# Relative-position products head by head, pair 0's rows placed by engines, and the loads of the attention pairs reordered

## The chip, the cores and the metric

One Trainium2 chip, all eight of its cores, each with one image of the batch and no traffic between them. The metric is the device time of the slowest core, in microseconds (us), the median of several runs. One more execution was profiled; all rows below are of its slowest core, core 4.

## The reference

Two layers in a row, each `x = x + attention(groupnorm(x))` on an image of 32 x 32 = 1024 positions with 192 channels, in float32:

```python
qkv = x @ qkv_w + qkv_b                      # 12 heads of 16 channels; layer 1 adds low-rank adapters to qkv_w
attn = (q * SCALE) @ k.T                     # 1024 x 1024 per head
rel_h = einsum('bhwc,hkc->bhwk', q, Rh)      # Rh[a, b] = rel_pos_h[a - b + 31]
rel_w = einsum('bhwc,wkc->bhwk', q, Rw)
attn = softmax(attn + rel_h[..., :, None] + rel_w[..., None, :])
out = (attn @ v) @ proj_w + proj_b
```

The group norm has 32 groups of 6 channels.

## The kernel before

Every core holds its image with channels in the partitions (two chunks of 96) and positions in the columns. Each layer runs in two stages.

**First stage: products with the weights and the tables.** After the norm, PE makes q and k (L511) for three quads of four heads each; ScalarE (L695) takes each result into a high part and DVE (L813) the rest, into `q_both` and `late` (`k_both`). Then come the products of q with the relative tables, 16 units of four lines (L546): units 0 to 7 are h (a line is a row of the image), 8 to 15 are w (a line is a column), for which POOL has turned q (L460). Each unit fills one of eight PSUM banks; ScalarE copies the high part (L700), DVE subtracts it for the low part (L819). h goes to `probs_ring`, w to `split` (`w_parts`). In a w unit, one product per line has all four heads in its 128 weight columns, with the heads in the fastest place, so head h stands in partitions h, h + 4, h + 8 and so on. Last come the v products, four units of eight instructions on PE (L557), each added to its bias by DVE (L830).

**Second stage: attention by pairs of heads.** Six pairs, each of eight steps, 48 steps in all. The positions' terms are part of the score product itself: the operand `q[i]` (one buffer for even pairs, one for odd) holds in 128 partitions q twice, its w rows (`COLUMNS`, 64 partitions) and its h rows (`MAIN` on, 16 partitions, four variants); `k[i]` holds k and a fixed one-hot pattern. A step has two score units (one per head, two products each, L564) into a ring of three PSUM buffers, ScalarE's exponential of each (L725) into a ring of three probability buffers, and eight instructions of value products (L574), four blocks of 32 weight columns side by side. PE's order is written out by hand: the scores of step n + 1, then the values of step n. DVE's `spread` (L837) copies the first variant of q, q and w rows, to the three others, and `normalise` (L843 to L862) ends a pair.

**How the operands get into `q[i]` and `k[i]`.** Pair 0 and pair 1 are loaded from SBUF to SBUF where they can be, and the rest goes through DRAM: POOL stores h in three parts (L464, `h_stored[2]`, `[1]`, `[0]` in this order), then w (L469), q and k (L472, L473), and SyncE loads each later pair from there. A semaphore `operands[i]` counts the loads; PE (in `ahead`) and DVE (in `spread`) wait for a pair's sum, `operand_loads(p)`. SyncE's order in a layer: q of pairs 0 and 1, k of pairs 0 and 1, h rows of pair 0 (L414, after the eighth rel unit), after the last rel unit the columns (w rows) of pair 0 and pair 1 (L388; one of pair 0's two is on ScalarE's queue), h rows of pair 1 (after `h_stored[0]`), and then one pair at a time, each after all value products of the pair that had the buffer. POOL holds its store of w until pair 0's operands are all there:

```python
    pool.wait_ge(S.rel_lo, REL_UNITS)
    pool.wait_ge(S.operands[0], 16 * operand_loads(0))
```

The first step of a layer on PE waits for the v additions before its third score unit; ScalarE's step n waits for `h_stored[2 - n]` for n below 3, as the probability buffers hold h until then.

## Time and profile before

| | us |
|---|---|
| median of 3 runs | 328.46 (328.14 to 330.72) |
| the profiled execution, its own time | 328.98 |
| span of its slowest core (core 4) | 327.2 |
| spans of the other cores | 323.4 to 326.6 |
| mean granted TensorE clock, core 4 | 0.973 |

The span is the time from a core's first instruction to its last; the execution's own time holds what lies around it too. In the rows, L numbers are lines of the kernel before, an operation is written `out<-in`, xN is a count of instructions, and brackets hold how long the engine was idle before and what ended that. PE is TensorE's product, PEld its weight load, SPq, ACTq and POOLq are DMA issues of an engine. One float32 product is two instructions on PE. q0 is POOL's DMA queue, q1 SyncE's, q10 ScalarE's.

### The profile page before, as it was taken

How to read it: one execution, taken by the hardware profiler on the slowest of the kernel's cores; microseconds unless marked ns; L12 is line 12 of the kernel's file. 1: busy time of each engine (PE TensorE's matmuls, PEld its weight loads, DVE VectorE, ACT ScalarE, POOL GpSimd, SP SyncE). 2: the span in 40 equal slices, each digit the busy share in tenths (PEclk: the TensorE clock that was granted, in tenths of full speed). 3: DMA queues.
4: the chain of work that ended last, by engine and by line, in shares of the span. 5: the costliest groups of instructions: out<-in, count | busy, mean ns of one | idle time of the engine just before them, and what ended most of it. 6: DMA issues, size and time to landing. Idle time of an engine off the chain costs nothing.

```text
span 327.2 us, 4349 instructions; the slowest of 8 cores (323.4 to 327.2 us)
## 1 busy us (share of the span) xinstructions
PE 300.3 (92%) x1665; PEld 154.9 (47%) x1665; DVE 175.5 (54%) x333; ACT 235.9 (72%) x273; POOL 35.4 (11%) x45
## 2 busy tenths in 40 slices
PE   2699967999999999999999996699999999999992
PEld 1589953344433344343358996333344343334420
DVE  1799644064394909291469964433455464728070
ACT  1278524889699999999428852499999989999911
POOL 5307206200000000000000720400000000000000
PEclk9999995999999999999999999699999999999997
DMA  6409898977154553500000989792717171720003
GB/s 157 95 23 135 209 339 227 293 207 188 35 109 117 101 126 80 144 2 1 0 3 0 148 193 372 198 367 95 178 31 185 38 187 40 171 55 2 0 0 104
DMA packets 12635, 40.52 MB, mean 124 GB/s; under 512 B 2664, under 2 KB 3544, under 8 KB 11584
## 3 DMA queue, kind: packets, MB, share of 16 engines
q1 hardware_dynamic: 9216, 24.14, 34.9%
q0 software_dynamic: 3120, 15.44, 14.0%
q10 hardware_dynamic: 272, 0.60, 0.7%
q8 instruction: 14, 0.23, 0.3%
q14 instruction: 13, 0.11, 0.1%
HBM read 18.41 MB, written 15.47 MB: 104 GB/s over the span
## 4 chain that ended last, share of the span: by engine, by line
PE 84%; DMA 8%; DVE 3%; SPq 1%; ACT 1%; issue 1%
PE scores L564 34%; PE acc L574 29%; PE scores L546 7%; DMA q<-split 6%; PE scores L511 5%; DMA v_bias<-in_L_v_bias 3%; PE scores L482 2%; PE acc L546 2%; PE scores L581 2%; DVE late L862 1%; PE acc L581 1%; PE acc L336 1%; DVE recips L850 1%; PE acc L640 1%; SPq L916 1%
## 5 line engine op out<-in xcount | busy, mean ns | idle before, releaser
L725 ACT ACTIVATE probs_ring<-scores 128x1024 f32<-128x1024 f32 x192 | 185.8, 1023 | 37.9 <-PE scores L564 37.8
L564 PE MATMUL scores<-q,k 128*128 128x512 f32 x384 | 117.6, 430 | 10.7 <-DMA q<-split 10.7
L564 PEld LDWEIGHTS scores<-q,k 128*128 128x128 f32 x384 | 67.0, 194 | 98.3 <-issue 46.4
L574 PE MATMUL acc<-probs_ring,v 128*32 128x512 f32 x768 | 102.8, 609 | 0.0
L837 DVE CAST q<-q 112x2048 fp32r<-112x2048 f32 x36 | 42.0, 1222 | 77.3 <-DMA q<-scratch_h 68.2
L862 DVE TENSOR_TENSOR late<-acc,inverses 32x512 f32<-32x512 f32 (+1 forms) x48 | 33.0, 687 | 1.5
L574 PEld LDWEIGHTS acc<-probs_ring,v 128*32 128x32 f32 x768 | 15.4, 108 | 36.7 <-issue 31.9
L460 POOL CAST q<-q_both 128x512 fp32r<-128x512 f32 x12 | 12.2, 1074 | 136.2 <-DVE q_both L813 136.2
L843 DVE STREAM_TRANSPOSE turned<-acc 128x512 f32<-128x512 f32 x12 | 8.6, 716 | 29.1 <-PE acc L574 28.9
L511 PE MATMUL scores<-split 96*128 96x512 f32 x72 | 18.7, 420 | 0.0
L482 PE MATMUL scores<-averages 96*96 96x192 f32 x48 | 12.2, 412 | 4.5 <-DMA averages<-in_averages 4.5
L511 PEld LDWEIGHTS scores<-split 96*128 96x128 f32 x72 | 14.5, 204 | 3.5 <-DVE split L802 0.4
L850 DVE RECIPROCAL recips<-turned 32x16 f32<-32x16 f32 x48 | 11.8, 245 | 1.5
L482 PEld LDWEIGHTS scores<-averages 96*96 96x96 f32 x48 | 9.3, 207 | 5.7 <-DMA averages<-in_averages 4.5
L735 ACT ACTIVATE x<-acc 96x512 f32<-96x512 f32 x2 | 1.2, 592 | 14.0 <-DVE stats L1076 7.5
L546 PE MATMUL scores<-q_both,table_h 128*128 128x96 f32 x96 | 11.0, 275 | 0.0
L546 PE MATMUL scores<-q,table_w 128*128 128x96 f32 x96 | 11.0, 275 | 0.0
L546 PEld LDWEIGHTS scores<-q,table_w 128*128 128x128 f32 x96 | 10.9, 192 | 0.0
L546 PEld LDWEIGHTS scores<-q_both,table_h 128*128 128x128 f32 x96 | 10.9, 192 | 0.0
L581 PE MATMUL scores<-late,proj_w 128*96 128x512 f32 (+1 forms) x24 | 10.4, 617 | 0.0
L683 ACT ACTIVATE std<-acc,eps 96x2 f32<-96x2 f32 x2 | 0.5, 258 | 13.2 <-PE acc L495 13.2
L695 ACT ACTIVATE q_both<-scores,qk_bias 64x512 fp32r<-64x512 f32 x12 | 8.2, 683 | 2.4 <-PE scores L511 2.2
(91 smaller groups left out, 211.5 us busy)
## 6 DMA issues: line engine op xcount, KB each, us to landing
scratch_h<-probs_ring POOLq DMA_DIRECT2D x6, 1024.0 KB, 10.2
q<-scratch_h SPq DMA_DIRECT2D x20, 256.0 KB
scratch_w<-split POOLq DMA_DIRECT2D x4, 1024.0 KB, 9.8
q<-scratch_w SPq DMA_DIRECT2D x8, 512.0 KB
k<-scratch_k SPq DMA_DIRECT2D x24, 128.0 KB
scratch_q<-q_both POOLq DMA_DIRECT2D x2, 1024.0 KB, 13.8
scratch_k<-late POOLq DMA_DIRECT2D x2, 1024.0 KB, 15.0
q<-scratch_q SPq DMA_DIRECT2D x8, 256.0 KB
```

The costliest lines, as they stand in the source:

```text
L460: nc.gpsimd.tensor_copy(turned, lines).then_inc(S.q_turned, 1)
L482: nc.tensor.matmul(t.banks[NC2 * NHALF - 1][0:CH, 0:2 * CH], t.averages[:, 0, :], t.averages[:].rearrange("p a c -> p (a c)"), start=True, ...
L511: last = nc.tensor.matmul(t.banks[u], (t.w_hi, t.w_lo)[w_part][:, c, bass.ts(tile, 128)], (t.x_hi, t.x_lo)[x_part][:, c, half(n)], start=( ...
L546: last = nc.tensor.matmul(dst, table, window(is_w, line), start=(i == 0), stop=(i == REL_LINES - 1), skip_group_check=True)
L564: last = nc.tensor.matmul(dst[:, half(n)], t.k[p % 2][:, e, bass.ts(s, 128)], t.q[p % 2][:, e, s // COLBLOCKS, half(n)], start=True, stop= ...
L574: last = nc.tensor.matmul(t.acc[p % 2][head_block(n, e), :], t.v[:, 2 * p + e, s, :], probs[:, e, half(n)], start=(s == 0), stop=(s == KTI ...
L581: return nc.tensor.matmul(dst, proj_w[rows, c, CH * oc:CH * (oc + 1)], t.heads[rows, c, queries], start=start, stop=stop)
L725: nc.scalar.activation(t.probs[n % P_RING][:, e, :], score_buffer(t, m)[:], ACT.Exp, bias=-SHIFT).then_inc(S.exp_done, 1)
L837: nc.vector.tensor_copy(t.q[p % 2][0:MAIN, :, v, :], t.q[p % 2][0:MAIN, :, 0, :].bitcast(F32)).then_inc(S.spread, 1)
L843: nc.vector.transpose(t.turned[:], acc[:]).then_inc(S.sums_turned, 1)
L850: nc.vector.reciprocal(t.recips[block, :], sums).then_inc(S.inverted, 1)
L862: nc.vector.tensor_tensor(t.heads[first:first + rows, chunk, half(n)], acc[block, :], t.inverses[block, :], ALU.mult).then_inc(S.behind_se ...
```

## The change

- **w products.** `table_w` is laid out head first, and a w line becomes four products with 32 weight columns each, one per head, into partitions 32h to 32h + 31. The w rows of one head are now 32 adjoining partitions. The columns of `scratch["w"]` follow that.
- **Pair 0's w rows** are no longer loaded by DMA. ScalarE copies the high part and DVE the low part, each in four copies (two heads, two halves of the columns), two after rel unit 12 and two after unit 16 (`HALF_W`), counted by the new semaphore `w_placed`. The two DMAs of pair 0's columns are gone (pair 0: 7 loads); pair 1's columns are four DMAs of one head and part each (11 loads).
- **v products.** Two units run right behind the w products, in banks 6 and 7; unit 2 stands behind score units 0 and 1 of pair 0, unit 3 behind score unit 2. The wait for all v additions moves ahead of the first value products. DVE makes pair 0's first spread between v units 1 and 2.
- **Probability buffers.** The ring has four; the third is `x_or_probs`, which holds the normed x for the v products until then. ScalarE's step 2 waits for the v products and step 3 for `h_stored[0]`.
- **SyncE's order.** q and k of pair 1 are loaded after `h_stored[1]` instead of behind pair 0's. A later pair's loads begin with its h rows, then w, q, k, and start when the last scores of the pair before the last buffer user are done (`s_done`) instead of its value products (`pv_done`).
- **POOL** stores w after the last rel unit without waiting for pair 0's operands.

```diff
 S_RING = 3
-P_RING = 3
+P_RING = 4
 REL_LINES = 4
...
 V_UNITS = KTILES // 2
+V_BANKS = (6, 7, 6, 7)
+HALF_W = (3 * REL_UNITS // 4, REL_UNITS)
 LINE = QUADS * SIDE
...
-    return sum(9 if m < 2 else 8 for m in range(p % 2, p + 1, 2))
+    return sum({0: 7, 1: 11}.get(m, 8) for m in range(p % 2, p + 1, 2))
...
         self.split = sb("split", [128, 2 * QUADS, N], F32R)
-        self.x_whole = sb("x_whole", [CH, NC2, N])
+        self.x_or_probs = sb("x_or_probs", [128, NC2, N])
         self.w = sb("w", [CH, NC2, 3 * C])
...
-        self.probs = [self.probs_ring[:, P_RING - 1 - i] for i in range(P_RING)]
+        self.probs = [self.probs_ring[:, 2], self.probs_ring[:, 1], self.x_or_probs[:], self.probs_ring[:, 0]]
+        self.x_whole = self.x_or_probs[0:CH]
         self.centred = self.probs[0][0:CH]
...
         nc.vector.tensor_tensor(t.table_h[:, :, e], rows, head.broadcast_to((128, HSPAN, VARIANTS, HALVES)), ALU.mult)
-    last = nc.vector.tensor_tensor(t.table_w[:], t.table_rows[:, 1, :].unsqueeze(2).broadcast_to((128, SPAN, HEADS4)),
-                                   t.own_head[:].unsqueeze(1).broadcast_to((128, SPAN, HEADS4)), ALU.mult)
+    head = t.own_head[:].rearrange("p (e g) -> p g e", g=HALVES).unsqueeze(3)
+    rows = t.table_rows[:, 1, :].unsqueeze(1).unsqueeze(1)
+    last = nc.vector.tensor_tensor(t.table_w[:].rearrange("p (g e) o -> p g e o", g=HALVES), rows.broadcast_to((128, HALVES, EACH, SPAN)),
+                                   head.broadcast_to((128, HALVES, EACH, SPAN)), ALU.mult)
     last.then_inc(W.table_set, 1)
...
-def place_columns(eng, t, S, p, parts):
-
-    for part in parts:
-        at = COLUMNS + SIDE * part
-        eng.dma_start(t.q[p][at:at + SIDE, :, 0, :].bitcast(F32), t.w_parts[part][p % 2:128:HALVES, 0, :].bitcast(F32)
-                      ).then_inc(S.operands[p], 16)
+def columns_of(t, p, e, part):
+
+    at, source = COLUMNS + SIDE * part, SIDE * (EACH * (p % 2) + e)
+    return t.q[p][at:at + SIDE, e, 0, :], t.w_parts[part][source:source + SIDE, 0, :].bitcast(F32)
+
+
+def half_columns(t, g, e, part):
+
+    return (a.rearrange("p (v g n) -> p v g n", v=VARIANTS, g=COLBLOCKS)[:, :, g] for a in columns_of(t, 0, e, part))
...
     def place_stored(p, i):
+        place_rows(p, i)
+        sp.wait_ge(S.w_stored, 32)
+        sp.dma_start(t.q[i][COLUMNS:AGAIN, :, 0, :].bitcast(F32), scratch["w"][:, p % 2, :, p // 2 - 1]).then_inc(S.operands[i], 16)
         sp.wait_ge(S.q_stored, 16)
...
         place_k(p, i)
-        sp.wait_ge(S.w_stored, 32)
-        sp.dma_start(t.q[i][COLUMNS:AGAIN, :, 0, :].bitcast(F32), scratch["w"][:, :, p % 2, p // 2 - 1]).then_inc(S.operands[i], 16)
-        place_rows(p, i)
...
     sp.wait_ge(S.qk_lo, splits_until("q", 0))
-    for p in range(2):
-        place_q(p, p)
+    place_q(0, 0)
     sp.wait_ge(S.qk_lo, splits_until("k", 0))
-    for p in range(2):
-        place_k(p, p)
+    place_k(0, 0)
     sp.wait_ge(S.rel_lo, REL_UNITS // 2)
     place_rows(0, 0)
+    sp.wait_ge(S.h_stored[1], 16)
+    place_q(1, 1)
+    place_k(1, 1)
     sp.wait_ge(S.rel_lo, REL_UNITS)
-    place_columns(sp, t, S, 0, (0,))
-    place_columns(sp, t, S, 1, (0, 1))
+    for part in range(2):
+        for e in range(EACH):
+            dst, src = columns_of(t, 1, e, part)
+            sp.dma_start(dst.bitcast(F32), src).then_inc(S.operands[1], 16)
     place_rows(1, 1)
...
         if 1 <= p < PAIRS - 1:
-            sp.wait_ge(S.pv_done, KTILES * p)
+            sp.wait_ge(S.s_done, 2 * KTILES * p)
             place_stored(p + 1, (p + 1) % 2)
...
     pool.wait_ge(S.rel_lo, REL_UNITS)
-    pool.wait_ge(S.operands[0], 16 * operand_loads(0))
     for part in range(2):
-        pool.dma_start(scratch["w"][SIDE * part:SIDE * (part + 1)].rearrange("o e g u n -> (o e g) u n"), t.w_parts[part][:, 1:QUADS].bitcast(F32)
-                       ).then_inc(S.w_stored, 16)
+        pool.dma_start(scratch["w"][SIDE * part:SIDE * (part + 1)].rearrange("o g e u n -> (g e) o (u n)"),
+                       t.w_parts[part][:, 1:QUADS].bitcast(F32).rearrange("p u n -> p (u n)")).then_inc(S.w_stored, 16)
     pool.wait_ge(S.qk_lo, 2 * QK_UNITS)
...
             if is_w:
-                table = t.table_w[:, SIDE - 1 - line:2 * SIDE - 1 - line].rearrange("p o h -> p (o h)")
-                dst = bank[:, bass.ts(i, LINE)].rearrange("p (u n) -> p u n", u=QUADS)
+                for h in range(HEADS4):
+                    table = t.table_w[:, h, SIDE - 1 - line:2 * SIDE - 1 - line]
+                    dst = bank[bass.ts(h, SIDE), bass.ts(i, LINE)].rearrange("p (u n) -> p u n", u=QUADS)
+                    last = nc.tensor.matmul(dst, table, window(is_w, line),
+                                            start=(i == 0), stop=(i == REL_LINES - 1), skip_group_check=True)
             else:
...
                 dst = bank.rearrange("p (u g r c) -> p u g r c", u=QUADS, g=COLBLOCKS, r=REL_LINES)[:, :, :, i]
-            last = nc.tensor.matmul(dst, table, window(is_w, line),
-                                    start=(i == 0), stop=(i == REL_LINES - 1), skip_group_check=True)
+                last = nc.tensor.matmul(dst, table, window(is_w, line),
+                                        start=(i == 0), stop=(i == REL_LINES - 1), skip_group_check=True)
         last.then_inc(S.rel_done, 1)
...
-    for u in range(V_UNITS):
-        unit = QK_UNITS + REL_UNITS + u
-        pe.wait_ge(S.rel_lo, REL_UNITS + u - 7)
+    def value_products(u):
+        if u < V_UNITS // 2:
+            pe.wait_ge(S.rel_lo, REL_UNITS - len(t.banks) + u + 1)
+        else:
+            pe.wait_ge(S.v_taken, u - V_UNITS // 2 + 1)
         pe.wait_ge(S.x_whole, NC2)
...
             for c in range(NC2):
-                last = nc.tensor.matmul(t.banks[unit % len(t.banks)][:, C * s:C * (s + 1)], t.x_whole[:, c, bass.ts(2 * u + s, 128)],
+                last = nc.tensor.matmul(t.banks[V_BANKS[u]][:, C * s:C * (s + 1)], t.x_whole[:, c, bass.ts(2 * u + s, 128)],
                                         t.w[:, c, 2 * C:3 * C], start=(c == 0), stop=(c == NC2 - 1))
         last.then_inc(S.v_done, 1)
-    pe.wait_ge(S.rel_lo, REL_UNITS)
...
-    pe.wait_ge(G.late_loaded, LATE_LOADS)
+    for u in range(V_UNITS // 2):
+        value_products(u)
+    pe.wait_ge(S.rel_lo, REL_UNITS)
+    pe.wait_ge(S.w_placed, 2 * EACH * COLBLOCKS)
     if exact:
+        for u in range(V_UNITS // 2, V_UNITS):
+            value_products(u)
+        pe.wait_ge(G.late_loaded, LATE_LOADS)
         pe.wait_ge(S.v_taken, V_UNITS)
...
-    def ahead(n):
-        p, s = divmod(n, KTILES)
-        for e in range(2):
-            m = 2 * n + e
+    def ahead(first, count):
+        for m in range(first, min(first + count, 2 * STEPS)):
+            p, u = divmod(m, 2 * KTILES)
+            s, e = divmod(u, 2)
             if s == 0 and e == 0:
...
                 pe.wait_ge(S.exp_done, m - S_RING + 1)
-            elif m == S_RING - 1:
-                pe.wait_ge(S.v_taken, V_UNITS)
             score_unit(p, e, s, score_buffer(t, m), True)
+        return first + count
...
-    ahead(0)
+    begun = ahead(0, 2)
+    value_products(2)
+    begun = ahead(begun, 1)
+    value_products(3)
+    pe.wait_ge(G.late_loaded, LATE_LOADS)
     for n in range(STEPS):
         p, s = divmod(n, KTILES)
-        if n + 1 < STEPS:
-            ahead(n + 1)
+        begun = ahead(begun, 2 * n + 4 - begun)
+        if n == 0:
+            pe.wait_ge(S.v_taken, V_UNITS)
         if n == STEPS - 2:
...
         nc.scalar.activation(high, src, ACT.Copy).then_inc(S.rel_hi, 1)
-
-    act.wait_ge(S.rel_lo, REL_UNITS)
-    place_columns(act, t, S, 0, (1,))
+        if u + 1 in HALF_W:
+            act.wait_ge(S.rel_hi, u + 1)
+            for e in range(EACH):
+                dst, src = half_columns(t, HALF_W.index(u + 1), e, 0)
+                nc.scalar.activation(dst, src, ACT.Copy).then_inc(S.w_placed, 1)
+
     nc.scalar.activation(t.warm[:], t.eps[:], ACT.Exp)
...
                 act.wait_ge(S.pv_done, n - P_RING + 1)
+            elif n == 2:
+                act.wait_ge(S.v_done, V_UNITS)
             else:
-                act.wait_ge(S.h_stored[QUADS - 1 - n], 16)
+                act.wait_ge(S.h_stored[(2, 1, None, 0)[n]], 16)
         for e in range(2):
...
         nc.vector.tensor_tensor(low, src, high.bitcast(F32), ALU.subtract).then_inc(S.rel_lo, 1)
+        if u + 1 in HALF_W:
+            dve.wait_ge(S.rel_lo, u + 1)
+            for e in range(EACH):
+                dst, src = half_columns(t, HALF_W.index(u + 1), e, 1)
+                nc.vector.tensor_copy(dst, src).then_inc(S.w_placed, 1)
+
+    def spread(p, variants):
+
+        dve.wait_ge(S.operands[p % 2], 16 * operand_loads(p))
+        if p == 0:
+            dve.wait_ge(S.w_placed, 2 * EACH * COLBLOCKS)
+        for v in variants:
+            nc.vector.tensor_copy(t.q[p % 2][0:MAIN, :, v, :], t.q[p % 2][0:MAIN, :, 0, :].bitcast(F32)).then_inc(S.spread, 1)
+
     dve.wait_ge(G.ones_set, 2)
     for u in range(V_UNITS):
-        bank = t.banks[(QK_UNITS + REL_UNITS + u) % len(t.banks)]
+        bank = t.banks[V_BANKS[u]]
         dve.wait_ge(S.v_done, u + 1)
...
         last.then_inc(S.v_taken, 1)
-
-    def spread(p):
-
-        dve.wait_ge(S.operands[p % 2], 16 * operand_loads(p))
-        for v in range(1, VARIANTS):
-            nc.vector.tensor_copy(t.q[p % 2][0:MAIN, :, v, :], t.q[p % 2][0:MAIN, :, 0, :].bitcast(F32)).then_inc(S.spread, 1)
-
+        if u == 1:
+            spread(0, (1,))
     def normalise(p):
...
```

## Rows read from the trace of the kernel before

**Rows 1.** The page, the granted TensorE clock in 40 slices, in tenths.

```profile
PEclk9999995999999999999999999699999999999997
```

**Rows 2.** The chain in order of time, both layers: start us, us, what.

```profile
41.79 9.33 DMA q<-split
...
51.25 3.75 PE scores L564 x8
...
55.00 1.86 PE acc L574 x8
...
113.63 1.00 PE acc L574 x8
114.62 1.12 PE scores L564 x4
...
207.13 3.75 PE scores L564 x8
...
210.88 0.99 PE acc L574 x8
```

**Rows 3.** The timeline of PE, layer 0: start us, us, engine, line, operation.

```profile
35.11 5.52 PE L546 MATMUL scores<-q,table_w 128*128 128x96 f32 x48
...
40.47 2.79 PE L557 MATMUL acc<-w,x_whole 96*128 96x192 f32 x16
...
60.22 0.16 PEld L574 LDWEIGHTS acc<-probs_ring,v 128*32 128x32 f32 x8 [0.37 <-issue]
```

**Rows 4.** The same timeline, the other engines and queues.

```profile
34.63 1.38 SPq L414 DMA_DIRECT2D q<-probs_ring  x2
...
34.92 2.14 POOL L464 DMA_DIRECT2D scratch_h<-probs_ring  x3 [3.58 <-DVE probs_ring L819]
...
40.67 0.49 ACT L700 ACTIVATE split<-scores 128x384 fp32r<-128x384 f32 x1 [0.40 <-PE scores L546]
...
41.20 0.56 DVE L819 TENSOR_TENSOR split<-scores,split 128x384 fp32r<-128x384 f32 x1 [0.34 <-ACT split L700]
...
51.67 2.03 POOL L469 DMA_DIRECT2D scratch_w<-split  x2 [14.61 <-DMA q<-split]
...
52.60 2.15 SPq L414 DMA_DIRECT2D q<-scratch_h  x2
```

**Rows 5.** The timeline where pair 1 begins, DVE and PE, layers 0 and 1.

```profile
66.52 3.50 DVE L837 CAST q<-q 112x2048 fp32r<-112x2048 f32 x3 [11.80 <-DMA q<-scratch_h]
...
69.70 1.19 PE L564 MATMUL scores<-q,k 128*128 128x512 f32 x4
...
218.01 3.50 DVE L837 CAST q<-q 112x2048 fp32r<-112x2048 f32 x3 [7.26 <-DMA q<-scratch_h]
...
224.53 1.20 PE L564 MATMUL scores<-q,k 128*128 128x512 f32 x4
```

**Rows 6.** DMA queues, 37 to 44, then 44 to 46 us; landing of the h stores.

```profile
q1 hardware_dynamic: 128, 0.46, 20.0%
...
q1 hardware_dynamic: 2, 0.01, 1.0%
...
DMA to landing us min/median/max: 8.4/10.3/16.2
```

**Rows 7.** DMA queues, windows 25 to 36, 46 to 52, 57 to 66, 209 to 218.

```profile
q1 hardware_dynamic: 484, 1.33, 94.8%
...
q1 hardware_dynamic: 233, 0.77, 56.5%
q0 software_dynamic: 103, 0.36, 19.8%
q10 hardware_dynamic: 80, 0.26, 17.7%
...
q0 software_dynamic: 290, 2.18, 85.6%
...
q0 software_dynamic: 334, 2.52, 81.4%
```

## What the change will do to the time, predicted from these rows

> **What bounds the kernel now.** I read the page first: TensorE (PE) is busy in nine tenths of nearly every slice, and its clock is full except around two slices and at the end [rows 1]. Then the chain of waits in order of time [rows 2]. In the attention part it alternates between four score products in 1.12 us and one step of value products in 1.00 us, so a step costs 2.12 us of PE, and it is PE all the way: the loads of pairs 1 to 5 and DVE end none of its steps, ScalarE hardly any time. The chain leaves PE in one place per layer: ahead of pair 0's first score it goes over the DMA `q<-split`, the columns of pair 0 (9.33 us of it in layer 0). Layer 1 repeats layer 0 155.9 us later (first scores at 207.13 and 51.25), so I work in layer 0's times and give layer 1's where they differ.
>
> Inside that gap [rows 3]: the w products run on PE to 40.6, then the v products, 2.79 us for two of their four units, so to about 45.9; after that PE has nothing until 51.25. Its clock falls to the lower level (1.2 GHz) over that pause: the first eight score products take 3.75 us and the first value step 1.86 instead of 1.00 [rows 2], and the page shows the dip in both layers [rows 1]. Value step 0 ends at 56.86, in layer 1 at 211.88.
>
> **What the change takes off the start.** Three things must now be there for the first score.
> 1. The w rows placed by ScalarE and DVE. Today their last unit ends at 41.16 and 41.76 [rows 4]. Four copies of 32x512 go on each engine, two of them behind the last unit. One on ScalarE is bounded by its 0.49 us for 384 elements [rows 4], so 0.5 to 0.7; on DVE by the spread (3.50 us for three casts of 2048, [rows 5]), so 0.3 to 0.5. Two of each run side by side and DVE begins later: ready at 42.4 to 42.9 if the w products keep their pace, about 41.6 if these are quicker.
> 2. The w products head by head: 32 lines x 4 heads with 32 weight columns each, in place of 32 lines with 128. A line is two passes, and 48 passes take 5.52 us, so 0.11 us a pass and 0.22 a line. Products of v with twice the moving columns (192) take 2.79/16 = 0.17 a pass, so at 96 columns it isn't the columns that set 0.11, but the weight load [rows 3]. The nearest rows for 32-column weights are the value products: eight weight loads fall within 0.16 us and eight products with 512 moving columns end in 1.00 us, four side by side [rows 2, 3]. 96 moving columns at v's rate (2.79/16 for 192) are 0.087 a pass, 0.17 a line, 5.6 us for the phase against 7.2: a gain of up to 1.6, and none if the loads of one head wait for its last product. I take the gain, but nothing hangs on it, see 3. If nothing overlapped it would be up to 4 x 7.2 = 29 us: a rival.
> 3. Pair 0's other operands. Its row loads are issued at 34.63 together with three stores of h at 34.92 [rows 4]. From 37 to 44 the hardware queue moves just these rows, 0.46 MB, beside the stores, and from 44 to 46 two packets [rows 6]; the rows are there at about 44.1. Nothing in the change makes them faster: both triggers stay where they are, and pair 1's k loads, which now end just before, are gone only from a time when the rows had not started.
>
> So the last of the three is the row load: first score at 44.1, 7.1 us earlier. Then v units 2 and 3 stand between the scores: 2 x 1.3 us [rows 3]. PE: scores 0, 1 (1.12), v 2 (1.3), score 2 (0.56), v 3 (1.3), then DVE's last v additions, some 0.8, beside score 3; value step: 1.00. That is 6.2 us, value step 0 ends at 50.3, **6.5 us earlier**; in layer 1, 200.0 + 6.2 = 206.2, **5.7 earlier**. Steps keep 2.12. The fourth probability buffer changes no step (ScalarE never waits for a value step in the chain); it moves the wait for the last h store from step 2 to step 3. With both clocks up the sum would be 12.2 us.
>
> **What is late next: pair 1.** PE wants pair 1's operands for score 16. Today that is at 69.70 and 224.53; DVE's spread of the same operands begins at 66.52 and 218.01, which is when they land [rows 5]: 3.2 and 6.5 us of slack. After the change score 16 would be due at 63.2 and 218.8, both about or before today's landing. So the gain is only as large as pair 1's loads allow, and the change moves them.
> - Today pair 1's q and k loads (768 KB) run between 25 and 36, when the queue had the engines to itself, at 123 GB/s (1.33 MB in 11 us at 94.8%, [rows 7]). Now they wait for the second h store, which lands 10.3 us after its issue, about 45.9 [rows 4, 6], so they begin at 46 to 48. That adds 768 KB / 123 = 6.2 us to what the queue has still to do.
> - Pair 0's columns (512 KB) leave it: today 0.77 + 0.26 MB in 6 us [rows 7] or 172 GB/s, so 3.0 us. Net +3.2 us at least.
> - The stores of w, q and k (4.2 MB) no longer wait for pair 0's columns. They were issued from 51.67 on [rows 4]; now they stand in POOL's queue at 41 and flow as soon as h is out, about 47, beside all of pair 1's loads instead of beside its last half MB. How strong that is: today the two row loads of pair 1, issued at 52.60 [rows 4], need 14 us for 0.5 MB beside these stores.
> The sum, as the engines are full: 4.2 MB of stores at 2.18 MB/(9 us x 0.856) = 283 GB/s, 14.8 us; pair 1's q, k and columns, 1.3 MB, 4 us if they run wholly beside stores and 10 us if alone; its rows 2 us. From 47 that is 68 to 74, less up to 2 us if the last store lets them pass. I take **69.5** (range 66 to 73). In layer 1 the stores run at 2.52/(9 x 0.814) = 344 GB/s, 12.2 us, and no next weights follow: from 203 it is 219 to 226, I take **222**.
>
> Score 16 thus starts at 69.5 instead of 69.7 and at 222 instead of 224.5: -0.2 and -2.5 us. PE has stood still for 6 us and for 3 us, and a pause of 5.4 us cost it the clock today [rows 2]. Coming back cold costs half of some 5 us: 2.4 in layer 0; in layer 1 I count half a chance, 1.2. Pairs 2 to 5 are asked for two steps earlier (scores done instead of values done) with rows first, and nothing waited for them before. Sum: -0.2 + 2.4 - 2.5 + 1.2 = +0.9 on the profiled execution's own 328.98 (span 327.17 and 1.8 around it), which lies 0.5 above the median 328.46. **Forecast 329.0 us**, no change.
>
> A rule that speaks against the change: the Trainium skill, "TensorE: Matmul & The Clock Gate", section "Back-to-back issue gap", says that with hardware decode off the sequencer spends about 62 ns on each MATMUL and that this binds once the products are shorter. As a mechanism here it is the second rival below. No row shows products packed closer than 0.087 us over more than the queue's content; the eight loads in 0.16 us come after a wait and may have been queued. By that rule alone the w phase would be an estimated 256 x 0.062 = 15.9 us instead of 5.6.
>
> **The rivals.**
> - *Pair 1 is in time.* If the hardware queue's small loads pass the stores, 46 + 2 + 6.2 + 3.0 + 2 = 59 to 65: then score 16 waits little, and -4 to -12 us are left, 317 to 325; the likely part of it is 322. For: in the window 46 to 52 the hardware queues got 74% of the engines' time against 20% for the stores [rows 7]. Against: from 57 to 66 it was 85.6% for the stores [rows 7]. Chance 0.30.
> - *Pair 1 is later still, or the w products are slow: slower than before.* The place is PE's wait for pair 1's operands. If each small load of the queue has to wait for a store's full share on its engine, q and k of pair 1 come after most of the 4.2 MB, landing at 73 and 226: +3.3 and +1.5, and both restarts cold, 4.9: +9.7, 338. It decides from a landing of 71.5 and 224 on. The same side is reached if a product of one head costs more than a quarter of today's line: at 15.9 us the w phase ends at 49, value step 0 at about 58, pair 1's columns are stored and moved 8 us later, and 1 to 6 us are lost, 330 to 335. Together 0.26.
> - *The start is not gained at all*, because the row load of pair 0 lands later beside the earlier w stores: against it, it lands before they are issued [rows 6]; it would give 329 as well, so it is in the forecast's case. That the w rows aren't placed by engines can't be: the columns' DMAs for pair 0 are gone from the code.
>
> **How the numbers follow.** My case (both ends of the landing, 66 to 71.5, clock lost once or twice) gives 325.5 to 332, chance 0.44. The rivals 0.30 below and 0.26 above. The range of 8 in 10 takes in the likely part of both: 320 to 336. A measurement here can tell about 1%, 3.3 us: faster 0.31, same 0.43, slower 0.26.
>
> **What would show it.** First scores at about 44 and 200, released by the row load of q, not by a w copy; the w phase near 5.6 us; value step 0 ending near 50.3; steps of 2.12 to score 15; then a pause of PE of several us that ends with a DMA into q or k of pair 1, with the spread of pair 1 beginning at 69 to 70; the clock down after it. It is wrong if there is no such pause (then faster by about what the start gave), if the first score is released by ScalarE, DVE or PE's own w products, or if a pause stands ahead of pair 2 as well.

## The result, and the profile after

The changed kernel is slower: 382.34 us median of four runs (375.82 to 403.49) against 328.62 before. In two of the four, 386.32 and 403.49, the cores of one die showed a lower granted clock, so the ratio, 1.144 (95% interval 1.133 to 1.155), and every difference below go by the other two, 375.82 and 378.36, with 377.1 as their middle; in the other kernels such runs move the median by 1.3 us at most. The forecast was 329.0, with 336 as the upper end. The profiled execution took 378.36 us; its slowest core spans 374.0 and is shown here.

The granted clock and the DMA engines' busy share, from the page, in 40 slices of 9.35 us (to be read against [rows 1]):

```profile
PEclk9999989855699999999999998995589999999999
DMA  7412996648405755730000459664830939480003
```

The clock is down for two long stretches, one in each layer, and in most slices of both the DMA engines are only three or four tenths busy. PE's timeline in layer 0, and the same place in layer 1 (answering to [rows 2], [rows 3] and [rows 5]; columns: start us, us, engine, line, operation, idle before it and what ended that):

```profile
35.44 1.53 PE L555 MATMUL acc<-q,table_w 128*32 128x96 f32 x64
36.78 4.46 PE L555 MATMUL scores<-q,table_w 128*32 128x96 f32 x192
...
46.77 1.17 PE L579 MATMUL scores<-q,k 128*128 128x512 f32 x4 [2.73 <-DMA q<-probs_ring]
47.77 2.15 PE L573 MATMUL acc<-w,x_or_probs 96*128 96x192 f32 x8
...
53.50 1.06 PE L589 MATMUL acc<-probs_ring,v 128*32 128x512 f32 x8 [0.38 <-DVE v L874]
...
94.37 2.08 PE L579 MATMUL scores<-q,k 128*128 128x512 f32 x4 [27.07 <-DMA q<-scratch_h]
...
228.62 1.45 PE L579 MATMUL scores<-q,k 128*128 128x512 f32 x4 [3.37 <-DMA q<-probs_ring]
...
269.66 2.07 PE L579 MATMUL scores<-q,k 128*128 128x512 f32 x4 [20.54 <-DMA q<-scratch_h]
```

The start is short now, and all of the loss stands in one place per layer: PE waits 27.07 and 20.54 us ahead of score 16, for pair 1. SyncE's queue and GpSimd's stores tell how that came (answering to [rows 4]; a group's time covers all its issues):

```profile
36.66 1.38 SPq L423 DMA_DIRECT2D q<-probs_ring  x2
48.65 8.46 SPq L408 DMA_DIRECT2D q<-q_both  x2
57.15 7.91 SPq L415 DMA_DIRECT2D k<-late  x3
65.10 9.71 SPq L450 DMA_DIRECT2D q<-split  x4
74.86 7.57 SPq L423 DMA_DIRECT2D q<-scratch_h  x4
...
91.92 1.78 SPq L415 DMA_DIRECT2D k<-scratch_k  x3
```

```profile
42.97 1.56 POOL L480 DMA_DIRECT2D scratch_w<-split  x2 [3.90 <-DVE split L849]
```

SyncE needed 2.4 to 4.2 us on average to hand over one of pair 1's first nine loads, where it takes 0.6 once the last store has landed (1.78 for three at 91.92). So pair 1's two row loads, the last ones, were only issued from 74.86 on (two of the four there are pair 2's), and had landed at 94.3. The stores themselves, from the page (KB each, median us from issue to landing), and the packets:

```profile
scratch_w<-split POOLq DMA_DIRECT2D x4, 1024.0 KB, 20.1
scratch_q<-q_both POOLq DMA_DIRECT2D x2, 1024.0 KB, 39.7
scratch_k<-late POOLq DMA_DIRECT2D x2, 1024.0 KB, 43.6
...
DMA packets 13916, 39.51 MB, mean 106 GB/s; under 512 B 4200, under 2 KB 5080, under 8 KB 12864
```

The kernel before has 9.8, 13.8 and 15.0 us there, and 2664 packets under 512 B, for the same bytes stored. Busy time by stretch of 10 us (the last two columns: DMA share, GB/s):

```profile
44.00:54.00 10.00, 6.89 (x33) 5.73 (x32) 4.30 (x17) 4.47 (x6) 1.65 (x3) 0.83 1.05 324
54.00:64.00 10.00, 10.00 (x60) 3.99 (x52) 1.71 (x2) 7.98 (x10) 3.59 (x6) 1.00 0.69 181
64.00:74.00 10.00, 3.30 (x21) 0.99 (x20) 0.00 (x0) 3.74 (x4) 0.00 (x0) 0.91 0.66 185
74.00:84.00 10.00, 0.00 (x0) 0.00 (x0) 0.00 (x0) 0.00 (x0) 0.00 (x0) 0.50 0.44 119
```

From 54 us on a third to over a half of the DMA engines' time is empty while the stores and pair 1's loads are in line. In the prediction's window of stores, 57 to 66, GpSimd's queue had 85.6% of their time and moved 2.18 MB [rows 7]; here it has 55.7% in that window and moves 1.45 MB. Engines that stand idle beside a line of work were the first sign that the stores may not reach them all.

### The profile page after: what moved, and what is told of

It reads as the page before. It is cut to its first block, busy times and chain, and to the rows that moved or that the text cites. A ratio compares the mean times of both kernels' runs of the same rounds, so it can differ in the third digit from the quotient of the medians.

```text
span 374.0 us, 5137 instructions; the slowest of 8 cores (366.7 to 374.0 us)
## 1 busy us (share of the span) xinstructions
PE 300.7 (80%) x2049; PEld 153.5 (41%) x2049; DVE 177.9 (48%) x341; ACT 241.4 (65%) x281; POOL 33.4 (9%) x45
## 3 DMA queue, kind: packets, MB, share of 16 engines
q0 software_dynamic: 4656, 15.44, 13.8%
## 4 chain that ended last, share of the span: by engine, by line
PE 61%; DMA 17%; SPq 16%; DVE 3%; issue 1%; ACT 1%; POOL 0%
PE scores L579 25%; PE acc L589 22%; DMA q<-scratch_h 8%; DMA scratch_h<-probs_ring 6%; SPq L450 5%; PE scores L522 5%; SPq L408 5%; SPq L415 4%; DMA v_bias<-in_L_v_bias 3%; PE scores L560 3%; PE scores L493 2%; PE scores L596 2%; DVE late L901 1%; PE acc L596 1%; SPq L423 1%; PE acc L560 1%
## 5 line engine op out<-in xcount | busy, mean ns | idle before, releaser
L755 ACT ACTIVATE probs_ring<-scores 128x1024 f32<-128x1024 f32 x144 | 140.1, 1024 | 77.4 <-PE scores L579 77.2
L579 PE MATMUL scores<-q,k 128*128 128x512 f32 x384 | 118.8, 431 | 53.7 <-DMA q<-scratch_h 47.6
L579 PEld LDWEIGHTS scores<-q,k 128*128 128x128 f32 x384 | 66.7, 193 | 141.6 <-DMA q<-scratch_h 49.4
L589 PE MATMUL acc<-probs_ring,v 128*32 128x512 f32 x576 | 78.4, 617 | 0.8 <-DVE v L874 0.8
L755 ACT ACTIVATE x_or_probs<-scores 128x1024 f32<-128x1024 f32 x48 | 46.6, 1024 | 7.2 <-PE scores L579 7.2
L589 PE MATMUL acc<-x_or_probs,v 128*32 128x512 f32 x192 | 25.6, 605 | 0.0
L589 PEld LDWEIGHTS acc<-probs_ring,v 128*32 128x32 f32 x576 | 11.6, 109 | 28.1 <-issue 25.6
L573 PE MATMUL acc<-w,x_or_probs 96*128 96x192 f32 x64 | 14.2, 379 | 0.0
L573 PEld LDWEIGHTS acc<-w,x_or_probs 96*128 96x128 f32 x64 | 13.0, 226 | 0.8
## 6 DMA issues: line engine op xcount, KB each, us to landing
scratch_w<-split POOLq DMA_DIRECT2D x4, 1024.0 KB, 20.1
scratch_k<-late POOLq DMA_DIRECT2D x2, 1024.0 KB, 43.6
```

The lines of the kernel that those rows point to most:

```text
L573: last = nc.tensor.matmul(t.banks[V_BANKS[u]][:, C * s:C * (s + 1)], t.x_whole[:, c, bass.ts(2 * u + s, 128)], t.w[:, c, 2 * C:3 * C], sta ...
L579: last = nc.tensor.matmul(dst[:, half(n)], t.k[p % 2][:, e, bass.ts(s, 128)], t.q[p % 2][:, e, s // COLBLOCKS, half(n)], start=True, stop= ...
L589: last = nc.tensor.matmul(t.acc[p % 2][head_block(n, e), :], t.v[:, 2 * p + e, s, :], probs[:, e, half(n)], start=(s == 0), stop=(s == KTI ...
L755: nc.scalar.activation(t.probs[n % P_RING][:, e, :], score_buffer(t, m)[:], ACT.Exp, bias=-SHIFT).then_inc(S.exp_done, 1)
```

## The experiments

Each median is of one set of runs beside the kernel before (328.7 to 330.2 us in these sets). Pauses are PE's idle time ahead of score 16 (layer 0 / layer 1) in the profiled execution, unless another place is named.

### 1. The form of the w store, or its time

The change stores the w rows at another time (not behind pair 0's loads any more) and in another form: each 1 MB store goes to 4 x 32 rows of 8 KB that lie 32 KB apart, where it went to 128 adjoining rows. **a_rows** keeps all of the change but the form (and loads those rows in two DMAs for each later pair):

```
-"w": dram("w", [2 * SIDE, HALVES, EACH, QUADS - 1, N])
+"w": dram("w", [2, HALVES, EACH, SIDE, QUADS - 1, N])
-pool.dma_start(scratch["w"][SIDE * part:...].rearrange("o g e u n -> (g e) o (u n)"), ...)
+pool.dma_start(scratch["w"][part].rearrange("g e o u n -> (g e o) (u n)"), ...)
```

> The changed kernel with one thing altered: the scratch tensor of w is laid out so that each of the two w stores writes 128 adjoining rows of 8192 bytes (one run of 1 MB) instead of 4 x 32 rows with a stride; a later pair's w rows are then loaded by two DMAs of 256 KB instead of one of 512. Shape theory (the 4 x 32 store is served by few of the 16 DMA engines, and SyncE's loads behind it wait for those): the store lands within 10 us, SyncE's issues take 0.6 to 1.4 us instead of 2.3, PE's wait ahead of pair 1 falls from 27 us to under 8, time 322 to 334 us. Timing theory (any store of w, q and k beside pair 1's loads blocks them, as the prediction's slower rival has it): the wait stays over 20 us and the time at 365 to 385 us.

Measured 344.1 us (341.56 to 346.64), ratio 1.042 [1.030, 1.055]; pauses 11.3 / 6.0 in place of 27.1 / 20.5, and the store lands after 12.8 us and not 20.1. The form costs 33 us (377.1 to 344.1). (The later expectations say 38, counted from 382.3.) But both theories missed: the time lies between their ranges, and a pause of 11.3 us is over the 8 of the shape theory, so the form isn't all of it.

**a_wait0** keeps the form and gives back the time: `pool.wait_ge(S.operands[0], 16 * operand_loads(0))` ahead of the store.

> The changed kernel, but POOL stores w only after all of pair 0's operands have landed, as in the kernel before; the 4 x 32 shape of the store stays. Shape theory: the store starts some 3 us later and still runs on few engines, time 365 to 390 us. Timing theory: the stores no longer precede pair 1's loads by so much, 330 to 350 us.

One run, 370.85 us, pauses 26.0 / 19.1, with the store issued at 44.1, inside the shape theory's range. The changed kernel's own runs begin at 375.8, so the wait bought 5 us or a little more. The time of the store is not the main cause.

**b_heads_32x4** and **b_heads_rows** are the kernel before, its order of loads kept, with only the w products head by head (so that a pair's columns come in two DMAs for each part) and the one or the other form of the store.

> The kernel before (its order of loads, its waits, three probability buffers, v products ahead of the scores) with only the w products head by head: columns of pairs 0 and 1 loaded by two DMAs of 128 KB each in place of one of 256, and the w store in the changed kernel's 4 x 32 rows. Shape theory: pair 0 starts as before (51 us), but pair 1's rows are issued at about 53 behind the uneven store and land late: a new wait ahead of pair 1 of over 5 us and perhaps ahead of pair 2, time 340 to 370 us. Timing theory: the store still waits for pair 0 as before, so 325 to 331 us.

> The same as the kernel before with the w products head by head, but the w store in adjoining rows (two w loads per later pair). Both theories: 325 to 331 us; the w phase takes 5.9 us instead of 7.2 and the first score moves by at most 1.5 us. If it is over 335, something else in the head-by-head layout is to blame.

Measured 349.86 us (one run) and 333.2 us (ratio 1.009 [1.004, 1.015]), the second 2 us above its range. The form costs 17 us in the old order too. It is paid in other places than the shape theory said, with no wait ahead of pair 1, but one for the next layer's adapter weights (`lora_b`) and one in layer 1 ahead of pair 2:

```profile
51.75 3.75 PE L570 MATMUL scores<-q,k 128*128 128x512 f32 x8 [7.02 <-DMA q<-split]
...
87.61 1.56 PE L336 MATMUL acc<-lora_b,lora_a 4*96 4x192 f32 x4 [5.68 <-DMA lora_b<-in_L_lora_b]
...
260.15 2.07 PE L570 MATMUL scores<-q,k 128*128 128x512 f32 x4 [7.76 <-DMA q<-scratch_h]
```

The heads alone bring nothing (1% is lost): the w phase is shorter, 6.2 us, but six column DMAs are issued in 10.48 us where three took 3.46 in the kernel before, and pair 0's first score waits for them as it did.

### 2. The order of pair 1's loads

15 us of loss are left in a_rows. **c_early** is a_rows with pair 1's q and k loads where they were before the change:

```
 place_q(0, 0)
+place_q(1, 1)
 ...
 place_k(0, 0)
+place_k(1, 1)
 ...
 place_rows(0, 0)
-sp.wait_ge(S.h_stored[1], 16)
-place_q(1, 1)
-place_k(1, 1)
```

> The changed kernel with the w rows stored to adjoining rows, and pair 1's q and k loads back where they were before the change (right behind pair 0's, without the wait for a store of h); its columns and rows stay behind the w copies. Theory A (what is left of the loss is that 2 MB of pair 1's loads are issued beside the stores of h, w, q and k): only pair 1's four column loads and its two row loads are left, the pause ahead of score 16 shrinks from 11.3 us to 0 to 4 us in both layers, and the time is 324 to 331 us. Theory B (the queue is late with any load, since the column and row loads that come last stand behind the stores all the same): the pause stays at 8 us or more and the time at 338 to 345.

Measured 330.4 us, ratio 1.003 [1.000, 1.006]; pause 8.6 in layer 0, none in layer 1. The time is what theory A said, the pause of layer 0 isn't: it is twice the upper bound. The order of these five loads costs 14 us.

**c_early_32x4** is the same order with the form of the change.

> The changed kernel as it is, its w rows stored in the form of 4 by 32 rows, with pair 1's q and k loads alone back in their old place. It crosses the two causes. If shape and order simply add (the shape cost 38 us in the changed kernel and 17 in the order of before), 345 to 360 us, with a pause ahead of score 16 that is 10 us or more shorter than 27 us in layer 0. If the shape alone is to blame and any load behind it waits until it is through, 370 or more, with the pause as long as before. If the order was the sole cause after all, 325 to 335.

Measured 362.1 us (1.092 [1.080, 1.103]), pauses 13.9 / 12.7, 2 us above the range for costs that add. Form and order do add: the form costs 32 us in this order and 33 in the other, the order 15 us with this form and 14 with the other.

**c_early_wait0** is c_early with the store of w waiting for pair 0's loads, and **c_wait1** is a_rows with the stores of w, q and k waiting for all of pair 1's.

> As the kernel with the early q and k loads, and GpSimd waits for pair 0's loads before it stores w, as it did before the change. Pair 0's row loads come last of these now, so the store starts at about 44 us and not at 42. Theory A: within 1.5 us of the kernel without the wait, at 323 to 331 us; the wait only shields pair 0's row loads (first score up to 0.5 us earlier). Rival (the store ahead of pair 1's columns is what delays them): 3 us or more faster than without the wait.

Measured 329.85 us (0.9985 [0.9935, 1.0036]), pause 6.7 in layer 0: within 1.5 us of the kernel without the wait, as theory A said.

> Order of SyncE as in the changed kernel, w rows stored to adjoining rows, and GpSimd's stores of w, q and k wait until all of pair 1 has landed. Theory A (pair 1 is late because its loads share the engines and the write path with those stores): SyncE's issues fall back to under 1.5 us each, pair 1 lands before 67 us, the pause ahead of score 16 goes, and the time is 322 to 329 us, if pair 2 still comes in time; where it doesn't, a pause moves to the scores of pair 2, of under 4 us. Rival (pair 1 is late because its loads are issued late, behind the store of h of quad 1 and the w copies): the pause stays at 6 us or more and the time is 335 or more.

Measured 352.3 us (1.062 [1.051, 1.072]): theory A was right on the loads and wrong on the time, and the rival's pause isn't there. SyncE issues pair 1's nine loads in 5.7 us (49.43 to 55.11), where they took 26.2 us in the changed kernel and 14.7 in a_rows. The place of pair 1's first score is free, and PE waits elsewhere:

```profile
49.43 1.23 SPq L408 DMA_DIRECT2D q<-q_both  x2
50.70 1.86 SPq L415 DMA_DIRECT2D k<-late  x3
52.61 2.50 SPq L453 DMA_DIRECT2D q<-split  x4
...
65.23 1.19 PE L583 MATMUL scores<-q,k 128*128 128x512 f32 x4
...
93.27 1.56 PE L340 MATMUL acc<-lora_b,lora_a 4*96 4x192 f32 x4 [16.25 <-DMA lora_b<-in_L_lora_b]
...
262.46 2.07 PE L583 MATMUL scores<-q,k 128*128 128x512 f32 x4 [6.11 <-DMA k<-scratch_k]
```

So the cause was right (without these stores beside them pair 1's loads are in time, if only by 0.1 us) and the remedy wrong: the stores begin at 65.11, when pair 1 is complete, and what stands behind them in GpSimd's queue, the next layer's weights with `lora_b`, comes 16 us late, and in layer 1 pair 2's k comes 6 us late.

### 3. Pair 1's rows

In c_early the last loads of pair 1 are its two row loads: they are read from the stored copy of h and so wait for the last store of h (the four issues in the first row are these two and the rows of pair 2):

```profile
51.40 12.56 SPq L423 DMA_DIRECT2D q<-scratch_h  x4
...
72.08 2.07 PE L581 MATMUL scores<-q,k 128*128 128x512 f32 x4 [8.60 <-DMA q<-scratch_h]
```

**d_rows** is c_early with these rows read from the buffer in which the tables were made, as pair 0's are, as soon as the w products no longer need q's buffer 1; a semaphore of their own keeps ScalarE's step 3, PE and DVE behind them.

```
-source = scratch["h"][p // 2, ..., p % 2] if p else t.h_parts[part][0:128:HALVES, 0, :]
+source = scratch["h"][p // 2, ..., p % 2] if p > 1 else t.h_parts[part][p:128:HALVES, 0, :]
 sp.wait_ge(S.rel_lo, REL_UNITS)
+place_rows(1, 1)
```

> The kernel with the early q and k loads, and pair 1's rows read from the buffer in which the tables were made (as pair 0's are), 9 us earlier than from the stored copy: SyncE issues them at about 41.5 us in place of 51.4, ahead of pair 1's columns. Theory A (pair 1 is still late because its row loads wait for the last store of h and then share the engines with the stores of w, q and k): the pause of 8.6 us ahead of score 16 shrinks to under 2 us and the time is 321 to 327 us, the start gained in both layers. Rival (the stores slow whatever is loaded beside them, the columns too, and a second load of rows from SBUF beside pair 0's takes time of its own): a pause of 4 us or more stays, released by the columns, and the time is 327 to 331.

Measured 322.2 us, ratio 0.980 [0.977, 0.982]: about 2% faster than the kernel before, and theory A. No pause ahead of score 16 in either layer; DVE's spread of pair 1, where its loads have landed, and the first value step:

```profile
61.24 3.50 DVE L874 CAST q<-q 112x2048 fp32r<-112x2048 f32 x3 [5.70 <-DMA q<-split]
```

```profile
45.28 2.04 PE L583 MATMUL scores<-q,k 128*128 128x512 f32 x4 [2.56 <-DMA q<-probs_ring]
...
53.33 1.06 PE L593 MATMUL acc<-probs_ring,v 128*32 128x512 f32 x8 [0.39 <-DVE v L886]
```

Score 16 comes 13.7 us behind that step where nothing holds it (51.52 to 65.23 in c_wait1), here at 67.0, so pair 1 is 5.8 us early. Of the kernels here only this one and its next variant are faster than the kernel before.

**d_rows_wait0** and **d_rows_wait1** let the stores wait for pair 0 and for pair 1.

> The same, and GpSimd's store of w waits for pair 0's loads, about 2 us. Theory A: as without the wait within 1.5 us, 321 to 327. Rival (the stores slow the columns): 2 us or more faster than without it.

Measured 322.8 us (0.981 [0.978, 0.984]): no difference, as theory A said.

> The same, and GpSimd's stores of w, q and k wait for all of pair 1, which is issued by 49 us now, so the stores start at 51 to 53 us, as in the kernel before (51.67). Theory A: no pause ahead of score 16, none at pair 2 or at the adapter weights (they waited 16 us when the stores began at 65 us), 319 to 325 us. Rival (what comes behind the stores is late again): a pause of 3 us or more at the adapter weights or at pair 2's first score, 326 or more.

Measured 337.6 us (1.022 [1.016, 1.027]): the rival. The stores began at 58.01 and not at 51 to 53, and the waits stand where the rival put them, 3.44 us for `lora_b`, until 83.91, and 4.79 for pair 2's k in layer 1, until 249.12. These stores have a deadline too.

**d_rows_32x4** is d_rows with the form of the change.

> The fastest kernel so far (pair 1's q and k loads early, its rows from the tables' buffer), and only the store of w put back to the form of the change, 4 by 32 rows. Theory A (the form of that store is a cost of its own, whatever the order of the loads: 38 us, 17 us and 32 us in the three pairs of kernels run so far): 340 to 355 us, the store 18 us or more to landing against 15.7, and a pause of 5 us or more ahead of score 16 or of pair 2's first score. Rival (the form hurts only loads that are issued behind it from memory; here all of pair 1 is read from SBUF, so the engines have slack): 322 to 328 us, no pause ahead of score 16.

Measured 352.6 us (1.066 [1.057, 1.075]), the store 19.6 us to landing: theory A in time and in that number, but not in the place. Pair 1 is in time. PE waits for ScalarE's step 3, which must not overwrite the rows before they are read, and for `lora_b`: 9.1 and 6.6 us in layer 0 on the slowest core, 1.6 to 5.6 and 3.9 to 7.9 on the others.

### 4. Why the form costs so much

Two rules fit so far: the outermost dimension of the store, 4, decides how many DMA engines serve it (rule K), or scattered pieces of 8 KB are slow to write (rule S). **e_four** keeps the scattered layout of the changed kernel and issues each store as four DMAs of 32 partitions, and **e_adjoin4** is a_rows with its adjoining rows only written down as 4 by 32.

> The changed kernel with its scattered layout of the w rows in memory as it is, but each 1 MB store is issued as four DMAs of 32 partitions, so that the outermost dimension of both sides is 32 and not 4. Rule K (the outermost dimension sets how many DMA engines share a DMA; 4 gives 4 engines): the stores are shared by all engines, and the kernel falls to the level of the kernel with adjoining rows, 338 to 348 us, pause ahead of score 16 at 9 to 14 us in layer 0. Rule S (the scattered destination, pieces of 8 KB each 32 KB apart, is what is slow to write): it stays at 370 to 390 us with a pause of 20 us or more.

Measured 352.1 us (1.071 [1.065, 1.076]), pauses 17.4 / 11.1: 25 of the 33 us come back with the scattered destination in place, but 352.1 and the pause lie between the two rules' ranges, nearer to the first.

> The kernel with the w rows stored to adjoining rows (344.1 us), where the same contiguous destination is only written down as 4 by 32 rows, by the layout in memory nothing else changed. Rule K: the store goes to few engines again, 365 to 390 us, if the outermost 4 reaches the instruction and isn't merged with the 32; if it is merged, 341 to 347. Rule S (the scattered destination): 341 to 347 us in any case.

Measured 344.5 us (1.045 [1.040, 1.049]), and with 12,509 packets just as many as a_rows. So the two dimensions seem to have been merged before they reached the DMA, and the run doesn't tell the rules apart. Its pauses, 13.0 / 6.8 for the 11.3 / 6.0 of a_rows, show how much these differ between two executions of what is probably the same.

**f_pad4** is a_rows with one unused row behind every 32, so that 4 and 32 can't be merged, and **f_four_adjoining** is a_rows with each store in four DMAs.

```
-"w": dram("w", [2, HALVES, EACH, SIDE, QUADS - 1, N])
+"w": dram("w", [2, HALVES, EACH, SIDE + 1, QUADS - 1, N])
```

> The kernel with adjoining rows (344.1 us) with one unused row of 8 KB left behind every 32 rows in memory, so that the two outer dimensions, 4 and 32, can't be merged: the writes lie as close as before but for that row. (The kernel in which the contiguous destination was only written as 4 by 32 took 344.5 us with the same 12,509 packets, so it was merged and told nothing.) Rule K (an outermost dimension of 4 puts a DMA on few engines): 370 to 390 us, about 4200 packets under 512 B as in the changed kernel, the store 18 us or more to landing. Rule S (scattered 8 KB pieces are slow to write): 341 to 348 us.

Measured 376.2 us (1.144 [1.136, 1.152]), the changed kernel's ratio; pause 29.6 in layer 0. Its page and its windows:

```profile
DMA packets 14046, 39.53 MB, mean 106 GB/s; under 512 B 4328, under 2 KB 5208, under 8 KB 12992
...
scratch_w<-split POOLq DMA_DIRECT2D x4, 1024.0 KB, 19.5
...
scratch_k<-late POOLq DMA_DIRECT2D x2, 1024.0 KB, 40.6
```

```profile
54.00:64.00 10.00, 8.57 (x52) 3.32 (x48) 0.00 (x0) 8.31 (x9) 0.86 (x2) 1.00 0.64 185
64.00:74.00 10.00, 0.00 (x0) 0.00 (x0) 0.00 (x0) 0.00 (x0) 0.00 (x0) 0.63 0.64 192
```

The same windows of a_rows, which differs by that one unused row (and the way of writing the pattern, which e_adjoin4 showed to cost nothing):

```profile
54.00:64.00 10.00, 10.00 (x60) 3.99 (x52) 0.00 (x0) 8.99 (x11) 3.32 (x6) 1.00 0.97 305
64.00:74.00 10.00, 1.09 (x9) 0.16 (x8) 0.00 (x0) 1.66 (x2) 0.00 (x0) 0.72 0.76 148
```

> The kernel with adjoining rows, each 1 MB store issued as four DMAs of 32 rows. The scattered kernel with four DMAs each took 352.1 us against 344.1 for adjoining rows in one DMA: if these 8 us are the price of eight smaller DMAs, this one takes 349 to 355; if they are the price of the scattered rows and their one 512 KB load, 342 to 347.

Measured 353.5 us (1.072 [1.065, 1.080]), in the first range: eight smaller DMAs cost 9 us against two, and the scattered rows nothing (352.1 against 353.5).

| w rows in memory | one DMA per 1 MB | four DMAs of 32 rows |
|---|---|---|
| scattered, outermost 4 | 377.1 | 352.1 |
| one spare row per 32, outermost 4 | 376.2 | not tried |
| adjoining, outermost 128 | 344.1 | 353.5 |

So it is the outer dimension of 4 that can't be merged with the 32, with rows that lie close as with scattered ones, and it costs 32 to 33 us. Two things stay open. No kernel with another outer number, say 16 by 8 rows, was run, so the 4 isn't told apart from having one dimension more. And both kernels with it have 1536 more packets under 512 B (4200 against 2664, 4328 against 2792), so that a price of small packets isn't excluded. The Trainium skill, "DMA: Bandwidth & Descriptors", section "Why a DMA increments its semaphore by 16 and not by 1", says that a DMA runs on the largest number of engines up to 16 that divides the slowest dimension of both sides; by that rule these stores had 4 engines and the old ones 16. The runs agree as far as they go: the busy share falls from 0.97 to 0.64 by one unused row. No row names the engines, so their number isn't shown.

## Why the prediction was wrong

The failed step is the sum under "What is late next": "4.2 MB of stores at 2.18 MB/(9 us x 0.856) = 283 GB/s, 14.8 us". It took the rate of the old stores for the new ones. The change puts the w store into another form, which stands in its diff, and I never costed it. In the window from which the rate was taken, 57 to 66, the queue moved 1.45 MB and not 2.18, and the k store, the last of them, landed 43.6 us after its issue (median of the layers), not some 15 to 20. This one step is worth 33 of the 48 us between the forecast and 377.1 (a_rows against the changed kernel). The two places in the profiled executions:

| step | predicted | measured |
|---|---|---|
| score 16, layer 0 | -0.2 | +24.7 (94.37 against 69.70) |
| its restart at the lower clock | +2.4 | +2.4 (2.00, 1.87, 1.74 from start to start for 1.12, 1.00, 1.12) |
| score 16, layer 1, added | -2.5 | +18.0 (269.66 - 224.53 - 24.7 - 2.4) |
| restart and end of layer 1 | +1.2 | +1.7 (span 46.8 longer, less the rows above) |

**Right.** The w phase takes 5.80 us (35.44 to 41.24; said 5.6). The copies of w take 0.65 and 0.43 us (said 0.5 to 0.7, 0.3 to 0.5). The first score is released by pair 0's row load, 10.1 us behind its issue at 36.66 (said 9.5). On this core everything begins 2 us later than on the one shown before, so times are read from that issue. Steps are 2.12 us, and a DMA into q of pair 1 ends the pause ahead of score 16, with the clock at 0.50 in it. The mechanism, pair 1's loads beside the stores, stood in the prediction as the likeliest case and, later still, as a rival ("landing at 73 and 226", 338 us). a_rows, where the form of the store is put back, shows it by itself: score 16 at 76.37 and not 69.5, and 344.1 us, 6 above even that rival. So with the form right the forecast would still have been 15 us too low. The two steps that follow cost 22 us together, and it had counted only 7 us for pair 1's lateness (329.0 against its 322 for pair 1 in time).

**Wrong besides.** The price of deferring pair 1's q and k behind a store of h, counted as 3.2 us of queue time, was 14 us (344.1 to 330.4): in a_rows SyncE hands over nine loads in 14.7 us, 1.6 us each, beside the stores. That pair 1's rows hang on the last store of h, which holds 8 us (330.4 to 322.2), was in the code and isn't in the prediction; the slack of 3.2 us before the change [rows 5] may have hidden it. The start was a little off as well. Value step 0 begins 16.8 us behind the row load's issue (said 14.7). The two units of v between the scores took 2.15 and 2.08 us, not 1.3. The row of 2.79 us for two units [rows 3] gives 1.4, and the pause ahead of the first score had cost the clock here, 0.50 from 49.4 to 50.6, which the sum puts at nothing. And the w store was issued at 42.97, before the row load had landed at 46.77, not after it.

**The rival of slow w products.** The rule of the Trainium skill of 62 ns for each MATMUL with hardware decode off ("TensorE: Matmul & The Clock Gate", "Back-to-back issue gap") would have made the w phase 15.9 us. The trace has 256 products in 5.80 us, 23 ns each: it doesn't bind here.

**What the whole change is worth.** The start that it gains is real: with form, q and k, and rows mended, the kernel runs at 322.2. That is the value that the prediction gave for "pair 1 in time" (322, chance 0.30), but of another kernel than the one that it was about. The gain was lost to three things downstream of the start, one of 33 and two of 14 and 8 us.

## What to carry to other kernels

Where a diff rewrites the access pattern of a DMA, cost it as a new operation, and look at the outermost dimension of both sides: here 128 rows in one DMA ran well and 4 x 32 rows that can't be merged cost 32 us, while cutting the store into DMAs of 32 rows gave most of that back, not all. When a start is moved forward, list every load and store of the next stage with its own release (a store that must land, a queue position) and its deadline, before the rates are summed. Stores can be neither too early nor too late: beside the next operands they slow the queue, and behind them they delay what stands after them.

## What the runs showed of the hardware

- One unused row behind every 32 in the destination of two stores per layer, which keeps its two outer dimensions apart, cost 32 us (344.1 to 376.2), and raised the packets under 512 B from 2792 to 4328.
- SyncE's issue of one small load took 0.6 us with none of the stores of w, q and k beside it and, beside them, 1.6 us on average in a_rows and 2.9 in the changed kernel, so that the same nine loads of pair 1 took 5.7 us to issue in c_wait1, 14.7 in a_rows and 26 in the changed kernel (48.65 to 74.81). What holds the queue up isn't shown.
- Cutting two 1 MB stores into eight of 256 KB, all else equal, cost 9 us (344.1 to 353.5), with the stores of q and k landing hardly later (19.7 and 22.6 us against 18.4 and 22.2) but pair 1's loads held up, SyncE's three k loads for 8.84 us against 4.56. Why is open.
